# Local attention on one NeuronCore: output projection issued in two parts, negated maxima in PSUM, row-sum reciprocal between the key scalings

## The chip, the core and the metric

The kernel runs on one NeuronCore of one Trainium2 chip. The metric is the device time of one execution in microseconds (us). PE is TensorE, DVE is VectorE, ACT is ScalarE, POOL is GpSimd, SP is SyncE, which issues the DMAs. TensorE's granted clock is given as a fraction of full speed: 1.00 is 2.4 GHz, 0.50 is 1.2 GHz.

## What is computed

The whole program is two blocks of a network on x of 8 x 512 x 128 floats. The change touches only the windowed ("local") attention of the first block's second branch, which runs in six layers, each followed by a feed-forward step:

```python
for i in range(DEPTH):                      # DEPTH = 6
    x = attn_layer(shift_tokens(x), Wqkv[i], q_scale[i], k_scale[i], Wo[i]) + x
    x = ffn_layer(shift_tokens(x), ...) + x

def attn_layer(x, Wqkv, qs, ksc, Wo):       # 16 heads of 64, window 32
    q, k, v = split(x @ Wqkv)               # then by heads
    q = l2norm(q) * qs;  k = l2norm(k) * ksc
    q = q * cos * scale + rotate_half(q) * sin * scale
    k = k * cos * inv   + rotate_half(k) * sin * inv
    sim = where(mask, -max, q @ k.T * 8)    # a query sees its own window of 32 and the one before
    out = softmax(sim) @ v
    return out @ Wo
```

## The kernel before

**Halves and items.** `local_attention` (line 565) works on 16 halves per layer: a half h is one sequence of 512 tokens with 8 of the 16 heads (as 4 places of 2 heads). A half has four items, t = 0 to 3, each 128 query rows by 8 heads by 96 keys. The six layers thus have 96 halves and 384 items. While the items of half h are worked on, the projections, rotations and norms of half g = h + 1 are made beside them. All engines run the same list of steps (line 595) in an order written out by hand, and meet through semaphores alone; each engine is strictly first in, first out.

**One item.** PE adds mask and scores into PSUM banks 0 and 1 (`scores`, line 912). DVE's `negmax` (line 660) reduces them to negated maxima `m.mx` (128 x 8, SBUF, line 663) and multiplies these by the query norms' reciprocals into `m.nm` (line 668). ACT's `exps` (line 814) makes the eight exponentials with their row sums (line 822). DVE's `row_sums` (line 671) takes the reciprocal (line 675), POOL's `normed` (line 728) multiplies the probabilities by it (line 731). One step later PE transposes them (`turn`, line 947), DVE and ACT copy the two halves out of PSUM (lines 681 and 812), and PE multiplies by the values (`values`, line 963); the result is copied into `m.at` by ACT (line 833).

**Beside the items.** In the steps t = 0 to 2 PE makes the eight query and key projections of g (line 864), ACT squares them (line 793), DVE multiplies them by the rotary tables (`rotary`, lines 618 and 622), SP's DMAs swap neighbouring rows, and POOL adds the parts (`rotated`, line 741). In t = 2 PE sums the squares (line 883) and ACT takes the roots (line 799). In t = 3 come the norms: `turn_norms` (PE, line 891), `reciprocal_norms` (DVE, lines 632 to 646, which splits the key norms in three bf16 parts, the last of them at line 645), `turn_parts` (PE, line 898, waits for these parts), `turned_parts` (DVE, line 652), four times `spread` (PE, line 910), which brings the norms' reciprocals to all partitions, and four times `scale` (DVE, line 658), which multiplies the keys by them.

**The output projection.** `project(h)` (line 969) multiplies a finished half by `wo` with eight passes of 512 columns (line 975), and DVE's `add` (line 683, the instruction at 686) adds it to the stream. It is done for half h - 1 at the end of PE's step t = 2 of half h.

**What orders step t = 3.** PE goes: scores, turn of the item before, turn_norms, values of the item before, turn_parts, spread 0 to 3, v_proj, the first two projections of half h + 2, and then step t = 0 of the next half. DVE goes: negmax, the copy of line 681, reciprocal_norms, add, turned_parts, row_sums, scale 0 to 3. These small results go through three PSUM banks in turn (`ring`, line 584); the projection of the half before has place 9 of 16, spread 0 has place 12 and spread 3 has place 15 on the same bank. So spread 0 waits for `add`, and spread 3 waits for the first `scale` (lines 904 to 909).

Of the kernel before, what the change touches and what calls it, by code (L numbers as in the profile page):

```python
# [8 lines left out]
ALU = mybir.AluOpType  # L9
ACT = mybir.ActivationFunctionType  # L10
AX = mybir.AxisListType
# [553 lines left out]
def local_attention(nc, m):  # L565
# [11 lines left out]
    with stage(nc, "loc", "xs", "a", "sq", "t2", "t1", "swap0", "swap1", "swap2", "sum", "ss", "sd", "nt", "rn", "mn",  # L577
# [2 lines left out]
        s_ps, a_ps, pt_ps, pv_ps = m.ps2[0], m.ps[2:5], m.ps[5:7], m.ps[7]  # L580
        v_ps = pt_ps[1]
        scored = s_ps[:, :, 0:PH * KB]

        def ring(g, use):

# [14 lines left out]
        def item(i):  # L600
            return 0 <= i < NI
# [9 lines left out]
        @block.vector  # L611
        def _(dve):
            def rotary(g, n):
                u, z = NU * g + n, n % 2
                dve.wait_ge(s["sq"], u + 1)
                if u >= 3:
                    dve.wait_ge(s[swap(u)], 32 * (u // 3))
                dve.tensor_tensor(m.t2[:, u % 3, :], ring(g, n), m.rot[:, 2 * z + 1, :], ALU.mult)\  # L618
                   .then_inc(s["t2"], 1)
                if u >= 4:  # L620
                    dve.wait_ge(s["sum"], u - 3)
                dve.tensor_tensor(m.t1[:, u % 4, :], ring(g, n), m.rot[:, 2 * z, :], ALU.mult).then_inc(s["t1"], 1)  # L622

            def reciprocal_norms(g):

                rn = m.rnl[:, g % 2, :, :, :].rearrange("p t (e z) x -> p t z e x", z=2)
                rq, rk = rn[:, :, 0, :, :], rn[:, :, 1, :, :]
                part = [m.parts[:, :, k, :].rearrange("p t (e x) -> p t e x", e=2) for k in range(3)]
                dve.wait_ge(s["nt"], g + 1)
                if g >= 2:  # L630
                    dve.wait_ge(s["exp"], KT * (g - 1))
                dve.reciprocal(m.rnl[:, g % 2, :, :, :],
                               ring(g, NU + 2).rearrange("p (t c x) -> p t c x", t=KT, c=4)[:, :, :, 0:4])\
                   .then_inc(s["rn"], 1)
                dve.wait_ge(s["rn"], g + 1)
                if g:
                    dve.wait_ge(s["rt"], g)
                dve.tensor_scalar(part[0], rk, NORM_MAX, None, ALU.min).then_inc(s["part"], 1)
                dve.wait_ge(s["part"], 3 * g + 1)
                dve.scalar_tensor_tensor(out=rk, in0=rk, scalar=NORM_MAX, in1=part[0], op0=ALU.min, op1=ALU.subtract)\  # L640
                   .then_inc(s["mn"], 1)
                dve.wait_ge(s["mn"], 2 * g + 1)
                dve.tensor_copy(part[1], rk).then_inc(s["part"], 1)
                dve.wait_ge(s["part"], 3 * g + 2)
                dve.tensor_tensor(part[2], rk, part[1], ALU.subtract).then_inc(s["part"], 1)
                dve.tensor_scalar(rq, rq, NORM_MAX, None, ALU.min).then_inc(s["mn"], 1)

            def turned_parts(g):
                dve.wait_ge(s["rt"], g + 1)
                if g:  # L650
                    dve.wait_ge(s["bc"], PH * g)
                dve.tensor_copy(m.rnT, ring(g, NU + 3).bitcast(BF16)[0:6 * PH, 0:T]).then_inc(s["rtev"], 1)

            def scale(g, pl):
                key = m.kz[:, place(g, pl), WIN:]
                dve.wait_ge(s["bc"], PH * g + pl + 1)
                dve.wait_ge(s["sum"], NU * g + 2 * pl + 2)
                dve.tensor_tensor(key, ring(g, NU + 4 + pl), key, ALU.mult).then_inc(s["unit"], 1)

            def negmax(i):  # L660
                h, t = divmod(i, KT)
                dve.wait_ge(s["score"], i + 1)
                dve.tensor_reduce(m.mx, scored.rearrange("p a (l k) -> p l a k", k=KB), AX.X, ALU.max, negate=True)\  # L663
                   .then_inc(s["mx"], 1)
                dve.wait_ge(s["mx"], i + 1)
                dve.wait_ge(s["mn"], 2 * (h + 1))
                rq = m.rnl.rearrange("p b t (e z) (j a) -> p b t z j e a", z=2, j=2)[:, h % 2, t, 0, :, :, :]
                dve.tensor_tensor(m.nm[:, i % 2, :].rearrange("p (j e a) -> p j e a", j=2, e=2),  # L668
                                  m.mx.rearrange("p (j e) a -> p j e a", j=2), rq, ALU.mult).then_inc(s["nm"], 1)

            def row_sums(i):
                dve.wait_ge(s["exp"], i + 1)
                if i >= 2:
                    dve.wait_ge(s["norm"], i - 1)
                dve.reciprocal(m.ri[:, i % 2, :], m.rsum[:, i % 2, :]).then_inc(s["ri"], 1)  # L675

            def probs_t(i):
                dve.wait_ge(s["turn"], i + 1)
                if i:
                    dve.wait_ge(s["pv"], 2 * i - 1)  # L680
                dve.tensor_copy(m.pt[0:KB, 0, :], pt_ps[0][0:KB, :]).then_inc(s["ptd"], 1)  # L681

            def add(h):
                here = slice(h // 2 * T, (h // 2 + 1) * T)
                dve.wait_ge(s["wo"], h + 1)
                dve.tensor_tensor(m.xn[:, here], ring(h + 2, NU + 1), m.xn[:, here], ALU.add).then_inc(s["out"], 1)

            for i, h, t, g in steps():
                units = UNITS[t] if g is not None else ()
                early = 2 if t < 2 else 1  # L690
                if item(i):
                    negmax(i)
                if item(i - 1):
                    probs_t(i - 1)
                if units:
                    rotary(g, units[0])
                if t == KT - 1 and g is not None:
                    reciprocal_norms(g)
                if t == KT - 1 and h >= 1:
                    add(h - 1)  # L700
                for n in units[1:early]:
                    rotary(g, n)
                if t == KT - 1 and g is not None:
                    turned_parts(g)
                if item(i):
                    row_sums(i)
                for n in units[early:]:
                    rotary(g, n)
                if t == KT - 1 and g is not None:
                    for pl in range(PH):  # L710
                        scale(g, pl)

        @block.gpsimd
        def _(pool):
# [139 lines left out]
        def _(pe):  # L854
# [111 lines left out]
                                       start=True, stop=True, skip_group_check=True)  # L966
                mm.then_inc(s["pv"], 1)

            def project(h):
                g = h + 2  # L970
                pe.wait_ge(s["atev"], KT * (h + 1))
                if g < NH:
                    pe.wait_ge(s["t1"], NU * g + 7)
                for pl in range(PH):
                    mm = pe.matmul(ring(g, NU + 1), m.wo[:, place(h, pl), :], m.at[:, h % 2, pl, :], start=(pl == 0),  # L975
                                   stop=(pl == PH - 1))
                mm.then_inc(s["wo"], 1)

            proj(0, 0)
            proj(0, 1)  # L980
            for i, h, t, g in steps():
                made = g is not None
                if item(i):
                    scores(i)
                if item(i - 1):
                    turn(i - 1)
                if made and t < 2:
                    proj(g, 3 * t + 2)
                if made and t == 2:
                    sums(g)  # L990
                if made and t == KT - 1:
                    turn_norms(g)
                if item(i - 1):
                    values(i - 1, 0)
                    values(i - 1, 1)
                if made and t < 2:
                    proj(g, 3 * t + 3)
                if made and t == KT - 1:
                    turn_parts(g)
                if made and t < 2:  # L1000
                    proj(g, 3 * t + 4)
                if t == 2 and h >= 1:
                    project(h - 1)
                if made and t == KT - 1:
                    for pl in range(PH):
                        spread(g, pl)
                if made:
                    v_proj(g, t)
                if made and t == KT - 1 and g + 1 < NH:
                    proj(g + 1, 0)  # L1010
                    proj(g + 1, 1)
# [841 lines left out]
def build(nc, d):  # L1853
# [4 lines left out]
    with ExitStack() as ctx:  # L1858
# [3 lines left out]
        def sb(scope, name, shape, dt=F32):  # L1862
            times[name] = times.get(name, 0) + 1
            t = scope.enter_context(nc.sbuf_tensor(f"{name}_{times[name]}", shape, dt))
            return t[tuple(slice(None) for _ in shape)]
# [21 lines left out]
        with ExitStack() as front:  # L1887
# [46 lines left out]
            with ExitStack() as scope:  # L1934
# [6 lines left out]
                with ExitStack() as inner:  # L1941
# [7 lines left out]
                    m.pt = sb(inner, "pt", [64 + WIN, 2, T])  # L1949
                    m.at = sb(inner, "at", [P, 2, HL // 4, T])  # L1950
                    m.nrm = sb(inner, "nrm", [P, T])
                    m.mx = sb(inner, "mx", [P, HL // 4, 2])
                    m.nm = sb(inner, "nm", [P, 2, HL // 2])
                    m.rsum = sb(inner, "rsum", [P, 2, HL // 2])
                    m.ri = sb(inner, "ri", [P, 2, HL // 2])
# [210 lines left out]
```

## Time and profile before

| | |
|---|---|
| device time, median of 3 runs | 6525.99 us (6524.55 to 6531.97) |
| the profiled execution's own time | 6527.21 us |
| its span, first to last instruction | 6525.4 us |
| busy share of the span | PE 81%, ACT 58%, DVE 52%, POOL 32% |
| mean granted PE clock | 0.887 |

The busy share is an average over stages of quite different kinds. The six layers of local attention take most of the span from 540 us to 4890 us; between them lie the feed-forward steps, before them the first attention, behind them the second block. In the timelines, a row is the start, the duration, the engine, the line and the operation, out<-in, the count of instructions that are merged in the row, and in brackets how long the engine had been idle before it and what released it. Matmul ends are modelled, so rows of PE can overlap a little; starts are what to compare.

### The profile page before, as it was taken

To read this page: it belongs to the slowest core of one execution; us is meant where nothing else is said; L and a number is where in the kernel's file an instruction comes from. 1 tells how busy PE (TensorE), PEld (TensorE's weight loads), DVE (VectorE), ACT (ScalarE), POOL (GpSimd) and SP (SyncE) were. 2 spreads that over 40 slices of the span, in tenths; PEclk is the share of its full clock that TensorE was granted. 3 is DMA by queue.
4 is the path that set the end of the run, shared out by engine and by line. 5 is a ranking of instruction groups with operands and counts; after the bars stand their busy time and mean duration, and the time that the engine had idled before them with its cause. 6 is when DMAs were issued, how large, how long until landed. Compare 5 with 4: busy or idle time off the path is not lost. (4 is left out here: it accounts for less than half of the span.)

```text
span 6525.4 us, 133543 instructions
## 1 busy us (share of the span) xinstructions
PE 5282.3 (81%) x49616; PEld 2684.4 (41%) x49616; DVE 3411.1 (52%) x6458; ACT 3770.5 (58%) x10637; POOL 2077.5 (32%) x1681
## 2 busy tenths in 40 slices
PE   7997888888888888788878888888876339989983
PEld 3223444344443444344443444444443115545562
DVE  4225565455645655456545566455546654434432
ACT  3886776377755777367755777467763015545520
POOL 0113443144412444044422444044430024253313
PEclk8999998899989999899989999899988559989996
DMA  0003332132322333133322333033320000000036
GB/s 19 1 1 105 95 100 80 53 101 90 99 63 71 100 95 95 38 98 96 102 73 62 92 99 102 30 105 93 95 86 4 0 32 2 1 3 1 1 106 62
DMA packets 264634, 416.33 MB, mean 64 GB/s; under 512 B 43602, under 2 KB 86121, under 8 KB 262016
## 3 DMA queue, kind: packets, MB, share of 16 engines
q1 hardware_dynamic: 259152, 399.82, 20.2%
q0 software_dynamic: 4784, 7.45, 1.4%
q8 instruction: 408, 6.68, 0.4%
q14 instruction: 290, 2.38, 0.1%
HBM read 53.12 MB, written 11.53 MB: 10 GB/s over the span
## 5 line engine op out<-in xcount | busy, mean ns | idle before, releaser
L822 ACT ACTIVATE pr<-banks,nm,rnl 128x96 f32<-128x96 f32 x3072 | 1276.7, 435 | 45.6 <-DVE nm L668 38.2
L731 POOL TENSOR_TENSOR pr<-pr,ri 128x768 f32<-128x768 f32 x384 | 564.6, 1470 | 1985.2 <-DVE ri L675 1985.2
L864 PE MATMUL banks<-xs,wqkv 128*128 128x512 f32 x1536 | 915.3, 694 | 110.6 <-POOL xs L725 70.9
L663 DVE TENSOR_REDUCE mx<-banks 128x8 f32<-128x768 f32 x384 | 367.7, 957 | 909.6 <-PE banks L931 909.6
L806 ACT ACTIVATE vst<-banks 128x512 f32<-128x512 f32 x384 | 229.4, 597 | 719.3 <-PE banks L874 719.3
L822 ACT ACTIVATION_READ_ACCUMULATOR pr<-banks,nm,rnl 128x1 f32 x3072 | 637.3, 207 | 0.0
L963 PE MATMUL banks<-pt,vb 96*64 96x64 f32 x12288 | 459.4, 230 | 173.7 <-DVE pt L681 173.7
L618 DVE TENSOR_TENSOR t<-banks,rot 128x512 f32<-128x512 f32 x768 | 519.5, 676 | 138.1 <-ACT sqs L793 138.1
L963 PEld LDWEIGHTS banks<-pt,vb 96*64 96x64 f32 x12288 | 405.4, 142 | 420.3 <-DVE pt L681 420.3
L741 POOL TENSOR_TENSOR xq<-xcsd,t 128x512 f32<-128x512 f32 x384 | 488.3, 1272 | 138.6 <-DMA t<-t 137.7
L622 DVE TENSOR_TENSOR xcsd<-banks,rot 128x512 f32<-128x512 f32 x768 | 519.9, 677 | 0.0
L793 ACT ACTIVATE sqs<-banks 128x512 f32<-128x512 f32 x768 | 442.4, 608 | 106.9 <-PE banks L864 106.9
L741 POOL TENSOR_TENSOR kz<-xcsd,t 128x512 f32<-128x512 f32 x384 | 489.9, 1276 | 39.4 <-DMA t<-t 38.8
L864 PEld LDWEIGHTS banks<-xs,wqkv 128*128 128x128 f32 x1536 | 290.6, 218 | 513.9 <-DVE xcsd L622 236.3
L874 PE MATMUL banks<-wqkv,xs 128*128 128x512 f32 x768 | 493.4, 729 | 0.0
L1199 POOL TENSOR_TENSOR pr<-pr,ri 128x256 f32<-128x256 f32 (+3 forms) x256 | 320.3, 1254 | 496.2 <-DVE ri L1235 496.2
L1285 ACT ACTIVATE pr<-banks,nm 128x512 f32<-128x512 f32 (+3 forms) x512 | 265.3, 524 | 259.2 <-DVE nm L1228 258.7
L975 PE MATMUL banks<-at,wo 128*128 128x512 f32 x768 | 380.1, 640 | 4.2 <-ACT at L833 4.2
L812 ACT ACTIVATE pt<-banks 96x512 f32<-96x512 f32 x384 | 230.9, 601 | 236.4 <-PE banks L947 235.8
L1228 DVE TENSOR_REDUCE nm<-banks 128x2 f32<-128x256 f32 (+3 forms) x256 | 210.9, 824 | 271.1 <-PE banks L1369 271.1
L931 PE MATMUL banks<-kz,xq 64*64 64x96 f32 x12288 | 349.7, 252 | 0.0
L675 DVE RECIPROCAL ri<-rsum 128x8 f32<-128x8 f32 x384 | 77.9, 203 | 477.0 <-ACT pr L822 477.0
(291 smaller groups left out, 8832.1 us busy)
## 6 DMA issues: line engine op xcount, KB each, us to landing
t<-t SPq DMA_DIRECT2D x1536, 128.0 KB, 2.1
vb<-vst SPq DMA_DIRECT2D x192, 384.0 KB, 4.3
vb<-vst SPq DMA_DIRECT2D x192, 256.0 KB, 3.6
vb<-vst SPq DMA_DIRECT2D x96, 128.0 KB, 5.0
wqkv<-p_Wqkv SPq DMA_DIRECT2D x7, 1536.0 KB, 8.9
wup<-p_wup SPq DMA_DIRECT2D x16, 512.0 KB, 4.3
rot<-c_rot SPq DMA_DIRECT2D x7, 1024.0 KB, 7.7
vb<-vst SPq DMA_DIRECT2D x96, 64.0 KB, 3.8
```

Source lines behind the costliest of these rows:

```text
L618: dve.tensor_tensor(m.t2[:, u % 3, :], ring(g, n), m.rot[:, 2 * z + 1, :], ALU.mult)\
L622: dve.tensor_tensor(m.t1[:, u % 4, :], ring(g, n), m.rot[:, 2 * z, :], ALU.mult).then_inc(s["t1"], 1)
L663: dve.tensor_reduce(m.mx, scored.rearrange("p a (l k) -> p l a k", k=KB), AX.X, ALU.max, negate=True)\
L731: pool.tensor_tensor(probs, probs, m.ri[:, i % 2, :].unsqueeze(2).to_broadcast([P, 2 * PH, KB]), ALU.mult).then_inc(s["norm"], 1)
L741: pool.tensor_tensor(out, m.t1[:, u % 4, :], m.t3[:, u % 3, :], ALU.add).then_inc(s["sum"], 1)
L793: act.activation(m.sqs[:, n, :], ring(g, n), ACT.Square).then_inc(s["sq"], 1)
L822: last = act.activation(m.pr[:, i % 2, pl, a, :], s_ps[:, a, pl * KB:(pl + 1) * KB], ACT.Exp, bias=m.nm[:, i % 2, 2 * pl + a:2 * pl + a + ...
L864: pe.matmul(ring(g, n), m.wqkv[:, col:col + P], m.xs[:, g // 2 % 2, :], start=True, stop=True)\
L874: pe.matmul(v_ps, m.xs[:, g // 2 % 2, t * P:(t + 1) * P], m.wqkv[:, at:at + PH * P], start=True, stop=True)\
L931: mm = pe.matmul(scored[u * QB:(u + 1) * QB, a, pl * KB:(pl + 1) * KB], m.qr[rows, place(h, pl), at:at + QB], m.kz[rows, place(h, pl), at: ...
L963: mm = pe.matmul(pv_ps[a * HDL:(a + 1) * HDL, pl * P + u * QB:pl * P + (u + 1) * QB], m.vb[0:KB, h % 2, 2 * t + u, hd * HDL:(hd + 1) * HDL ...
L975: mm = pe.matmul(ring(g, NU + 1), m.wo[:, place(h, pl), :], m.at[:, h % 2, pl, :], start=(pl == 0), stop=(pl == PH - 1))
```

## The change

The output projection of half h - 1 is cut in two parts of two places each: the first stays where it was, at the end of PE's step t = 2, the second goes into step t = 3 behind turn_norms, followed at once by turn_parts, which so moves ahead of the values. On DVE, `add` moves behind `turned_parts`, and two of the four `scale` go ahead of `row_sums`. The negated maxima are written to 8 free columns of the score bank in PSUM instead of to `m.mx` in SBUF, which is no longer there. No engine has more or fewer instructions.

```diff
+        maxima = s_ps[:, 0, PH * KB:PH * KB + 2 * PH]
@@ negmax
-                dve.tensor_reduce(m.mx, scored.rearrange("p a (l k) -> p l a k", k=KB), AX.X, ALU.max, negate=True)\
+                dve.tensor_reduce(maxima.rearrange("p (l a) -> p l a", a=2), scored.rearrange("p a (l k) -> p l a k", k=KB), AX.X, ALU.max, negate=True)\
                    .then_inc(s["mx"], 1)
                 dve.wait_ge(s["mx"], i + 1)
                 dve.wait_ge(s["mn"], 2 * (h + 1))
...
-                                  m.mx.rearrange("p (j e) a -> p j e a", j=2), rq, ALU.mult).then_inc(s["nm"], 1)
+                                  maxima.rearrange("p (j e a) -> p j e a", j=2, e=2), rq, ALU.mult).then_inc(s["nm"], 1)
@@ DVE's steps
-                if t == KT - 1 and h >= 1:
-                    add(h - 1)
                 for n in units[1:early]:
                     rotary(g, n)
                 if t == KT - 1 and g is not None:
                     turned_parts(g)
+                if t == KT - 1 and h >= 1:
+                    add(h - 1)
+                if t == KT - 1 and g is not None:
+                    scale(g, 0)
+                    scale(g, 1)
                 if item(i):
                     row_sums(i)
                 for n in units[early:]:
                     rotary(g, n)
                 if t == KT - 1 and g is not None:
-                    for pl in range(PH):
-                        scale(g, pl)
+                    scale(g, 2)
+                    scale(g, 3)
@@ PE
-            def project(h):
+            def project(h, pairs):
                 g = h + 2
-                pe.wait_ge(s["atev"], KT * (h + 1))
-                if g < NH:
-                    pe.wait_ge(s["t1"], NU * g + 7)
-                for pl in range(PH):
+                if pairs[0] == 0:
+                    pe.wait_ge(s["atev"], KT * (h + 1))
+                    if g < NH:
+                        pe.wait_ge(s["t1"], NU * g + 7)
+                for pl in pairs:
                     mm = pe.matmul(ring(g, NU + 1), m.wo[:, place(h, pl), :], m.at[:, h % 2, pl, :], start=(pl == 0),
-                                   stop=(pl == PH - 1))
-                mm.then_inc(s["wo"], 1)
+                                   stop=(pl == PH - 1), skip_group_check=True)
+                if pairs[-1] == PH - 1:
+                    mm.then_inc(s["wo"], 1)
@@ PE's steps
                 if made and t == KT - 1:
                     turn_norms(g)
+                if t == KT - 1 and h >= 1:
+                    project(h - 1, (2, 3))
+                if made and t == KT - 1:
+                    turn_parts(g)
                 if item(i - 1):
                     values(i - 1, 0)
                     values(i - 1, 1)
                 if made and t < 2:
                     proj(g, 3 * t + 3)
-                if made and t == KT - 1:
-                    turn_parts(g)
                 if made and t < 2:
                     proj(g, 3 * t + 4)
                 if t == 2 and h >= 1:
-                    project(h - 1)
+                    project(h - 1, (0, 1))
@@ SBUF
-                    m.mx = sb(inner, "mx", [P, HL // 4, 2])
```

## Rows read from the trace of the kernel before

**Rows 1.** The page: busy time, share of the span and instructions of each engine

```profile
PE 5282.3 (81%) x49616; PEld 2684.4 (41%) x49616; DVE 3411.1 (52%) x6458; ACT 3770.5 (58%) x10637; POOL 2077.5 (32%) x1681
```

**Rows 2.** Stretches: length, PE, PEld, DVE, ACT, POOL busy (count), clock, DMA share, GB/s

```profile
4333.24:4825.47 492.23, 428.14 (x5047) 219.29 (x5046) 296.77 (x572) 357.80 (x1131) 212.74 (x169) 0.94 0.32 97
sum 2948.52, PE 2563.23 PEld 1314.80 DVE 1779.18 ACT 2146.51 POOL 1275.56; mean PE 427.21 PEld 219.13 DVE 296.53 ACT 357.75 POOL 212.59
```

**Rows 3.** Timeline of PE, from the projection of step t = 2 on

```profile
1500.02 3.70 PE L975 MATMUL banks<-at,wo 128*128 128x512 f32 x8
...
1504.51 0.34 PE L919 MATMUL banks<-mlocal,pair 64*128 64x384 bf16 x2
...
1506.18 0.66 PE L891 MATMUL banks<-ident,nrm 128*128 128x128 f32 x4
1507.54 1.15 PE L963 MATMUL banks<-pt,vb 96*64 96x64 f32 x32 [0.71 <-DVE pt L681]
1508.89 0.39 PE L898 MATMUL banks<-ident,parts 128*24 128x128 bf16 x4 [0.20 <-DVE parts L645]
1509.90 0.82 PE L910 MATMUL banks<-rnT,spread 24*128 24x512 bf16 x3 [0.61 <-DVE rnT L652]
1512.56 0.58 PE L910 MATMUL banks<-rnT,spread 24*128 24x512 bf16 x1 [1.85 <-DVE kz L658]
1513.07 2.07 PE L874 MATMUL banks<-wqkv,xs 128*128 128x512 f32 x2
```

**Rows 4.** Stretches of the same half: length, busy by engine, and the granted clock

```profile
1509.90:1512.56 2.66, 0.82 (x3) 0.28 (x4) 0.92 (x3) 1.71 (x9) 0.64 (x1) 0.99 0.00 0
1512.56:1515.92 3.36, 3.36 (x5) 1.37 (x6) 1.65 (x3) 0.73 (x2) 2.05 (x3) 0.50 0.00 0
...
1524.64:1532.80 8.16, 6.99 (x93) 3.60 (x92) 6.42 (x11) 6.44 (x22) 5.27 (x5) 1.00 0.30 115
```

**Rows 5.** Timeline of ACT at the end of step t = 2

```profile
1502.39 0.69 ACT L799 ACTIVATE nrm<-banks,zcol 128x512 f32<-128x512 f32 x1
```

**Rows 6.** Timeline of DVE in step t = 3

```profile
1508.64 0.19 DVE L645 TENSOR_TENSOR parts<-rnl,parts 128x32 bf16<-128x32 f32 x1
...
1508.84 0.68 DVE L686 TENSOR_TENSOR xn<-banks,xn 128x512 f32<-128x512 f32 x1
1509.44 0.40 DVE L652 COPY rnT<-banks 24x512 bf16<-24x512 bf16 x1
1511.64 0.20 DVE L675 RECIPROCAL ri<-rsum 128x8 f32<-128x8 f32 x1 [1.80 <-ACT pr L822]
1511.76 2.44 DVE L658 TENSOR_TENSOR kz<-banks,kz 128x512 f32<-128x512 f32 x4
```

**Rows 7.** Timeline of POOL in steps t = 3 and t = 1

```profile
1504.60 1.27 POOL L741 TENSOR_TENSOR kz<-xcsd,t 128x512 f32<-128x512 f32 x1 [0.28 <-DMA t<-t]
1511.92 1.47 POOL L731 TENSOR_TENSOR pr<-pr,ri 128x768 f32<-128x768 f32 x1 [6.05 <-DVE ri L675]
...
1526.55 1.26 POOL L741 TENSOR_TENSOR kz<-xcsd,t 128x512 f32<-128x512 f32 x1
```

**Rows 8.** Timeline of DVE in step t = 1

```profile
1526.86 0.98 DVE L668 TENSOR_TENSOR nm<-mx,rnl 128x8 f32<-128x8 f32 x1
```

**Rows 9.** Groups of three DVE lines: minimum, median, maximum in ns; first and last start

```profile
L668 DVE TENSOR_TENSOR nm<-mx,rnl x384: 166/168/1254, 548.6 to 4862.1; 128x8 f32<-128x8 f32 x192
...
L622 DVE TENSOR_TENSOR xcsd<-banks,rot x768: 669/677/683, 523.0 to 4822.8; 128x512 f32<-128x512 f32 x192
...
L242 DVE TENSOR_TENSOR sqs<-ident,rsn x72: 691/691/694, 29.5 to 5011.6; 128x512 f32<-128x512 f32 x72
```

**Rows 10.** Timeline of PE: the values in step t = 0 and in step t = 1

```profile
1520.33 1.15 PE L963 MATMUL banks<-pt,vb 96*64 96x64 f32 x32 [0.24 <-DVE pt L681]
...
1528.49 1.15 PE L963 MATMUL banks<-pt,vb 96*64 96x64 f32 x32 [1.05 <-DVE pt L681]
```

**Rows 11.** Group of the values' matmuls: busy, mean ns, and idle time before them

```profile
L963 PE MATMUL banks<-pt,vb 96*64 96x64 f32 x12288 | 459.4, 230 | 173.7 <-DVE pt L681 173.7
```

## The prediction

> **What bounds the kernel now.** I read the page first, then long stretches, then the timeline of one half engine by engine. TensorE is busy for 81% of the span and no other engine for 60% [rows 1]. The six steady parts of local attention (step t = 3 of half 1 to that of half 14, 13 halves in each layer) sum to 2948.5 us, or 37.80 us per half, and PE is busy for 2563.2 of them [rows 2]. So PE idles 385.3/78 = 4.9 us per half. The clock is the second loss: it is 0.94 in the row shown and 0.94 or 0.95 in all six. At 0.945 the same PE work costs 0.055 x 37.80 = 2.1 us per half more than at full clock.
>
> Both losses sit in step t = 3. Its scores start at 1504.51. PE then waits 0.71, 0.20, 0.61 and 1.85 us: 3.37 us in some six [rows 3]. The first wait is for the copy out of PSUM, the second for the split norms, the third for the copy of the turned parts, the last and longest for the first key scaling, because spread 3 wants the bank that spread 0 used. Behind the last wait the clock is 0.50 for 3.36 us, in which PE is busy throughout [rows 4]: v_proj's two passes take 2.07 us [rows 3]. In step t = 1 PE idles 1.17 of 8.16 us and keeps 1.00 [rows 4]. So the fall belongs to the long emptiness of t = 3.
>
> **The project moved.** Its eight passes take 3.54 us from start to the next row's start (3.70 as modelled [rows 3]), so half is 1.78 us, and scores of t = 3 start that much earlier. What they need is there: the square root ends at 1503.08 [rows 5], turn_norms would come at 1504.41. With S for the new start of the scores (old S = 1504.51), turn_norms ends at S + 2.25. The four moved passes fill S + 2.25 to 4.05. The split norms end at 1508.64 + 0.19, which is S + 4.32 [rows 6]; nothing in front of them on DVE moves, so turn_parts starts at S + 4.39 after 0.34 us idle. It takes 0.35, the values 1.1, to S + 5.85. No wait is new here: the copies for the values were ready at S + 3.0.
>
> **add behind turned_parts, two scalings ahead of the reciprocal.** DVE copies the turned parts from S + 4.85 to 5.25, then adds to S + 5.85 (0.68 with an overlap of some 0.08 between DVE instructions) [rows 6]. spread 0 waits for that add; it starts at S + 5.92, where the old one was at S + 5.39 [rows 3]. That is 0.53 later, but the first scaling no longer stands behind the reciprocal, which waited for the exponentials until S + 7.13 [rows 6]. It runs from S + 6.40 to 7.08, and spread 3 starts at S + 7.2, 0.12 behind it as in the old trace, after 0.45 us idle. Old: S + 8.05. This gives 0.85 us. Sum for step t = 3: 1.78 + 0.85 = **2.63 us per half**; the idle of 3.37 becomes 0.34 + 0.07 + 0.45 = 0.86, a difference of 2.5, which agrees.
>
> Who pays: the reciprocal comes behind the second scaling, at S + 7.6 in place of 7.13. POOL's multiplication (1.47 us [rows 7]) ends at about S + 9.35. PE asks for it in the turn of the next step: v_proj starts at S + 7.45, it and two projections take 0.95 + 1.72, scores 1.2, so the turn is at S + 11.3. Slack 1.9 us: cost nothing. SP's DMAs keep their place.
>
> **Maxima in PSUM.** In t = 1 the small multiplication took 0.98 us, from 1526.86 to 1527.84; POOL's addition ran from 1526.55 to 1527.81 [rows 7, 8]. The same instruction takes 0.166 when undisturbed and up to 1.25 [rows 9]. It reads two SBUF operands. L622, which reads one operand in PSUM and one in SBUF, 768 times and often beside POOL, never took more than 683 ns against 677 [rows 9]. So the stretching should vanish. PE sees it in t = 1: 1.05 us wait for the copy behind it, against 0.24 in t = 0 [rows 10]. Of all 173.7 us [rows 11], 90 x 0.71 = 64 are t = 3's (in the sum above), 90 x 2 x 0.24 = 43 remain, some 30 are the last halves' of the layers; 37 are left, 0.41 per half. In t = 2 the exponentials gain as well, but PE doesn't wait for them: nothing.
>
> The price of DVE writing 8 columns to PSUM and reading them back isn't in the trace. Lower bound: 14 ns gained, as L622 against L242, which has both inputs in SBUF (677 and 691) [rows 9]. Upper bound: the small instruction doubles, 0.17 us, in three steps whose copy PE waits for: 84 x 3 x 0.17 = 43 us. I take 0, nearest to L622. The Trainium skill ("VectorE: DVE Perf Modes", the section on the TRN2 errata) speaks against this edit: a VectorE operation with a PSUM source has 120 fixed cycles instead of 58, 65 ns more, an estimate of 16 us over the three steps. Rows 9 show the PSUM-sourced operation 14 ns shorter, so the row decides.
>
> **The clock.** After the change PE's idle in t = 3 is 0.86 us in some five, less than the 1.17 of t = 1, which left the clock at 1.00 [rows 4]. I expect no fall in the steady halves: 2.1 x 78 = 162 us, less some 7 us that fell on idle time: 155.
>
> **The sum.** 78 steady halves: 2.63 x 78 = 205; 0.41 x 78 = 32; clock 155. At the edges, per layer: the last step t = 3 with norms, 2.6 and its v_proj at full clock 1.0; half 0, which has no project to fill the wait (about 2.1 us idle in one piece stays, and with it a fall of the clock), 0.85 for the earlier spread 3, and some 1.7 more, an estimate, if its fall is over 3.4 us sooner; its t = 1, 0.4; the last half, whose project runs partly at the lower clock, 1.8: 8.35 x 6 = 50. Total 442; less 5 for late split norms (rival 2) 437. Against the profiled execution: 6527.2 - 437 = 6090. That execution is 1.2 us above the median of the runs shown, so against the median it is 6089. I say **6089 us**. A measurement of this kernel tells some 0.2%, 13 us, from no change.
>
> **The rivals.** (1) *The clock still falls* once in each half. For it: the spreads and turns between the waits are short, and what remains idle (0.34, 0.45) is still close together. Against: t = 1. It gives back about 1.7 us in each of 84 halves, 143 (1.7 is half of the 3.36 at 0.50 in rows 4): 6232. (2) *The split norms come late.* Since t = 3 starts 1.78 us earlier and POOL's last key addition doesn't, this one ends at 1505.87 [rows 7], S + 3.14 at the new S, and later in other halves; DVE's splitting has two-SBUF-operand instructions from about S + 3.7. A hold of 0.35 us in every half costs 84 x 0.35 = 29, and where the idle time then reaches t = 1's the clock falls in some: 6120 to 6150. In few halves it is my 5 us. (3) *PSUM doesn't free the small multiplication*: 32 lost in the steady halves and 2 at the edges, 6123. (4) *Slower*: the clock at 0.50 not for 3.4 us but for over 10 us more in each half. The whole gain is 437/84 = 5.2 us per half, so it decides from 10.4 us of added low clock, in v_proj, the projections and step t = 0. Price at 12 us: 84 x 0.8 = 67 slower, 6595. Against: every row of t = 0 to 2 with PE as dense as there is at 1.00. (5) *Nothing happens*, because PE at the earlier start meets another wait, such as the copies of v or the square root: 6526. The square root is there 1.3 us before.
>
> **How the numbers follow.** Forecast 0.66, (1) 0.18, (2) 0.06, (3) 0.06, (4) 0.02, (5) 0.02. The forecast alone spans 6050 to 6130: below, if POOL never disturbs and the edges gain more; above, with 43 us for PSUM. The range over the cases goes to 6250 for (1), from 6050: it leaves out (4), (5) and tails. Faster 0.96, same 0.02, slower 0.02.
>
> **What would show it.** Per half 32.6 to 32.9 us between the scores of two steps t = 3. In t = 3: spread 3 about 7.2 us behind the scores, with under 0.6 us idle before it; L898 in front of the values; clock 1.00 through v_proj, whose two passes take 1.02. L668 at one duration under 0.25 us, its PSUM reduction still near 0.96. The values' wait in t = 1 at 0.24. I am wrong if the clock is 0.50 behind spread 3, or if a wait over 0.5 us stands before L898.

## The result, and the profile after

The changed kernel takes 6189.28 us, the median of four runs (6153.64 to 6200.8), against 6528.98 us before: a ratio of 0.9468, with a 95% interval of 0.9428 to 0.9509. The forecast was 6089 with a range of 6050 to 6250, and faster. The size lies inside the range, 100 us above the point; the profiled execution (6194.2 us, span 6192.4) is 333 us shorter than the one before, where 437 were forecast.

The page of the changed kernel, to be held against [rows 1]:

```profile
PE 5210.0 (84%) x49616; PEld 2655.9 (43%) x49616; DVE 3348.5 (54%) x6458; ACT 3743.4 (60%) x10637; POOL 2077.3 (34%) x1681
...
PEclk8998999899989998999989998999986589989996
```

The six steady parts as stretches (same columns as [rows 2]); the first and the fourth layer, and the sum:

```profile
602.21:1037.91 435.70, 408.23 (x5045) 211.75 (x5045) 287.69 (x572) 353.14 (x1131) 212.71 (x168) 0.98 0.36 110
...
2663.37:3107.59 444.22, 416.54 (x5046) 214.69 (x5046) 287.95 (x572) 353.70 (x1131) 212.78 (x168) 0.97 0.36 107
...
sum 2653.06, PE 2487.66 PEld 1283.98 DVE 1726.97 ACT 2121.37 POOL 1276.15; mean PE 414.61 PEld 214.00 DVE 287.83 ACT 353.56 POOL 212.69
```

The 78 halves went from 2948.5 to 2653.1 us: 295 of the 333 us are here. PE's idle time in them went from 385.3 to 165.4, its busy time from 2563.2 to 2487.7. A half is 34.01 us on the mean, but no half has that length: measured from scores to scores of step t = 3, 31 of the 78 take 33.0 to 33.2 us and 47 take 34.6 to 34.8. The first layer has 9 short ones of 13, the others 4 or 6. A half of the short kind, on PE (to be held against [rows 3]):

```profile
1421.54 0.34 PE L923 MATMUL banks<-mlocal,pair 64*128 64x384 bf16 x2
...
1423.21 0.66 PE L895 MATMUL banks<-ident,nrm 128*128 128x128 f32 x4
1423.70 1.88 PE L981 MATMUL banks<-at,wo 128*128 128x512 f32 x4
1425.93 0.39 PE L902 MATMUL banks<-ident,parts 128*24 128x128 bf16 x4 [0.34 <-DVE parts L646]
1426.25 1.15 PE L967 MATMUL banks<-pt,vb 96*64 96x64 f32 x32
1427.51 0.80 PE L914 MATMUL banks<-rnT,spread 24*128 24x512 bf16 x3
1428.76 0.37 PE L914 MATMUL banks<-rnT,spread 24*128 24x512 bf16 x1 [0.44 <-DVE kz L659]
1429.06 1.12 PE L878 MATMUL banks<-wqkv,xs 128*128 128x512 f32 x2
```

With S = 1421.54, turn_parts starts at S + 4.39, spread 0 at S + 5.97, spread 3 at S + 7.22, v_proj at S + 7.52. The forecast had S + 4.39, 5.92, 7.2 and 7.45. The next half is of the other kind. Up to spread 3 it is the same to 0.01 us, then v_proj's two passes take 1.71 in place of 1.12, and the stretches around show the granted clock (the eighth number; 0.50 is 1.2 GHz):

```profile
1428.00:1431.74 3.74, 3.30 (x9) 1.25 (x8) 2.47 (x5) 2.16 (x7) 2.12 (x3) 1.00 0.01 2
1462.46:1465.87 3.41, 3.41 (x5) 1.35 (x4) 1.00 (x2) 1.45 (x3) 1.40 (x1) 0.50 0.03 8
1459.05:1462.46 3.41, 2.85 (x41) 1.75 (x40) 2.56 (x6) 2.58 (x14) 0.07 (x1) 1.00 0.03 5
```

In the 3.41 us at 0.50 PE is busy throughout, which costs 1.7 us: the difference between the two kinds of half. In the 3.41 us in front of it PE had idled no more than 0.56 us. The same stretch of the short half, cut at the same distance from its scores, holds the same work and 0.55 us idle, and the clock stays at 1.00 behind it:

```profile
1426.06:1429.47 3.41, 2.86 (x41) 1.76 (x40) 2.56 (x6) 2.58 (x14) 0.07 (x1) 1.00 0.02 5
1429.47:1432.88 3.41, 3.41 (x40) 1.66 (x38) 1.00 (x2) 2.17 (x4) 2.61 (x3) 1.00 0.21 47
```

Over all 78 halves the medians agree too: in both kinds 0.35 us before turn_parts and 0.44 before spread 3. So what step t = 3 itself holds doesn't decide alone whether the clock falls in it.

DVE in step t = 3 of this long half (scores at 1454.53; to be held against [rows 6]): the copy, the add behind it, two scalings, the reciprocal, two scalings.

```profile
1458.67 0.19 DVE L646 TENSOR_TENSOR parts<-rnl,parts 128x32 bf16<-128x32 f32 x1
...
1459.35 0.41 DVE L653 COPY rnT<-banks 24x512 bf16<-24x512 bf16 x1 [0.40 <-PE banks L902]
1459.69 0.67 DVE L687 TENSOR_TENSOR xn<-banks,xn 128x512 f32<-128x512 f32 x1
1460.91 1.29 DVE L659 TENSOR_TENSOR kz<-banks,kz 128x512 f32<-128x512 f32 x2 [0.56 <-PE banks L914]
1462.12 0.19 DVE L676 RECIPROCAL ri<-rsum 128x8 f32<-128x8 f32 x1
1462.23 1.24 DVE L659 TENSOR_TENSOR kz<-banks,kz 128x512 f32<-128x512 f32 x2
```

The small multiplication by line (minimum, median, maximum; to be held against L668 in [rows 9]), and the values' group on the page (against [rows 11]):

```profile
L669 DVE TENSOR_TENSOR nm<-banks,rnl x384: 166/166/168, 546.9 to 4516.9; 128x8 f32<-128x8 f32 x192
```

```profile
L967 PE MATMUL banks<-pt,vb 96*64 96x64 f32 x12288 | 459.0, 230 | 66.2 <-DVE pt L682 66.2
```

Its maximum fell from 1254 to 168 ns. Before the values PE waits 66.2 us instead of 173.7: 61 us of step t = 3 and 40 of t = 1 are gone, the rest in the last halves.

### The profile page after: what moved, and what is told of

It reads as the page before. It is cut to its first block and busy times, and to the rows that moved or that the text cites. A ratio compares the mean times of both kernels' runs of the same rounds, so it can differ in the third digit from the quotient of the medians.

```text
span 6192.4 us, 133543 instructions
## 1 busy us (share of the span) xinstructions
PE 5210.0 (84%) x49616; PEld 2655.9 (43%) x49616; DVE 3348.5 (54%) x6458; ACT 3743.4 (60%) x10637; POOL 2077.3 (34%) x1681
## 3 DMA queue, kind: packets, MB, share of 16 engines
q0 software_dynamic: 4784, 7.45, 1.4%
## 5 line engine op out<-in xcount | busy, mean ns | idle before, releaser
L868 PE MATMUL banks<-xs,wqkv 128*128 128x512 f32 x1536 | 895.0, 680 | 109.3 <-POOL xs L729 70.1
L664 DVE TENSOR_REDUCE banks<-banks 128x8 f32<-128x768 f32 x384 | 371.2, 967 | 697.4 <-PE banks L935 696.6
L826 ACT ACTIVATION_READ_ACCUMULATOR pr<-banks,nm,rnl 128x1 f32 x3072 | 662.6, 216 | 0.0
L967 PE MATMUL banks<-pt,vb 96*64 96x64 f32 x12288 | 459.0, 230 | 66.2 <-DVE pt L682 66.2
L878 PE MATMUL banks<-wqkv,xs 128*128 128x512 f32 x768 | 452.9, 675 | 0.0
L981 PE MATMUL banks<-at,wo 128*128 128x512 f32 x768 | 394.5, 640 | 4.2 <-ACT at L837 4.2
L443 ACT ACTIVATE tanh<-banks,tbias 128x1024 f32<-128x1024 f32 x256 | 268.6, 1111 | 77.1 <-PE banks L517 77.0
```

What stands on the lines that cost most here:

```text
L664: dve.tensor_reduce(maxima.rearrange("p (l a) -> p l a", a=2), scored.rearrange("p a (l k) -> p l a k", k=KB), AX.X, ALU.max, negate=True)\
L826: last = act.activation(m.pr[:, i % 2, pl, a, :], s_ps[:, a, pl * KB:(pl + 1) * KB], ACT.Exp, bias=m.nm[:, i % 2, 2 * pl + a:2 * pl + a + ...
L868: pe.matmul(ring(g, n), m.wqkv[:, col:col + P], m.xs[:, g // 2 % 2, :], start=True, stop=True)\
L878: pe.matmul(v_ps, m.xs[:, g // 2 % 2, t * P:(t + 1) * P], m.wqkv[:, at:at + PH * P], start=True, stop=True)\
L967: mm = pe.matmul(pv_ps[a * HDL:(a + 1) * HDL, pl * P + u * QB:pl * P + (u + 1) * QB], m.vb[0:KB, h % 2, 2 * t + u, hd * HDL:(hd + 1) * HDL ...
```

## The experiments

Times are medians; a ratio is to the kernel before, timed beside it, with its 95% interval in brackets. A fall is a stretch in which the clock is at 0.50. "Steady" is the sum of the six steady parts, cut as above.

**Maxima in PSUM, alone.** The kernel before with

```diff
+        maxima = s_ps[:, 0, PH * KB:PH * KB + 2 * PH]
-                dve.tensor_reduce(m.mx, scored...
+                dve.tensor_reduce(maxima..., scored...
```

> The kernel before with the negated maxima in PSUM and nothing else. My account: the small multiplication that makes the scaled maxima takes 0.17 us in every item, also beside POOL's additions; PE's wait for the copied probabilities in step t = 1 falls to 0.24 us; 32 to 37 us gained, 6492, if PE sets the pace there. Rival: the placement frees nothing, durations up to 1.2 us stay, 6527. Second rival: the waits go, but the clock falls for as long or longer in each half and gives the saving back, so the halves stay at 37.55 us and the time stays within 15 us of 6527.

6498.1 us, ratio 0.9944 (0.9928 to 0.9961). The size is the first account's (its 32 to 37 us), but in the steady halves the saving goes the way of the second rival. Steady, this kernel (against the sum in [rows 2]):

```profile
606.71:1095.05 488.34, 435.83 (x5046) 220.42 (x5046) 286.73 (x572) 353.73 (x1131) 212.35 (x169) 0.91 0.32 98
...
sum 2930.88, PE 2615.56 PEld 1322.51 DVE 1720.44 ACT 2122.20 POOL 1275.28; mean PE 435.93 PEld 220.42 DVE 286.74 ACT 353.70 POOL 212.55
```

PE idles 315.3 us instead of 385.3, but is busy for 52 us more with the same instructions: the clock went from 0.94 and 0.95 to 0.91. The clock is low for 6.8 us in 73 of the 78 halves, against 20 before. From the eighth on the halves of a layer take 37.55 us; in the kernel before the last four take 37.5 to 37.6. Of 70 us of idle time saved, 18 remain in the steady halves; the rest of what the kernel gained lies outside them and was not followed up.

**Two scalings ahead of the reciprocal, alone.**

```diff
                     turned_parts(g)
+                    scale(g, 0)
+                    scale(g, 1)
                 if item(i):
                     row_sums(i)
...
-                    for pl in range(PH):
-                        scale(g, pl)
+                    scale(g, 2)
+                    scale(g, 3)
```

> The kernel before with two of the four key scalings ahead of the row sums' reciprocal, and nothing else. Counted from the start of the scores of step t = 3, spread 3 starts at 6.7 us instead of 8.05, since the first scaling no longer waits for the exponentials; PE's idle time before it falls from 1.85 to 0.5. That is 1.35 us in each of 90 halves, 121 us: 6405 if the clock falls as before. If idle time in this stretch alone made the clock fall (0.71, 0.20, 0.61 and 0.5 us are left of 3.37), it falls less often and the time is down to 6300.

6483.06 us, ratio 0.9915 (0.9898 to 0.9931): neither 6405 nor 6300. On PE the edit does what it should:

```profile
1495.34 0.87 PE L912 MATMUL banks<-rnT,spread 24*128 24x512 bf16 x3 [0.62 <-DVE rnT L652]
1496.60 0.58 PE L912 MATMUL banks<-rnT,spread 24*128 24x512 bf16 x1 [0.39 <-DVE kz L658]
1497.11 2.07 PE L876 MATMUL banks<-wqkv,xs 128*128 128x512 f32 x2
```

The wait before spread 3 is 0.39 us instead of 1.85. But the clock is low for 6.8 us in 76 of the 78 halves, where the kernel before had 3.4 in 58. Stretches of the same half:

```profile
1497.00:1499.00 2.00, 2.00 (x4) 0.85 (x4) 1.42 (x4) 0.05 (x1) 1.48 (x2) 0.50 0.00 0
1499.00:1501.00 2.00, 2.00 (x4) 0.97 (x3) 0.00 (x0) 1.15 (x3) 1.21 (x2) 0.50 0.01 4
1501.00:1503.00 2.00, 2.00 (x4) 0.33 (x3) 0.00 (x0) 0.89 (x2) 0.00 (x0) 0.55 0.87 174
```

Its halves mostly take 37.3 to 37.6 us again. Idle time fell by 117 us in the steady parts (268.5), busy time rose by 93 (2656.3).

**Both of these together, the projection left where it was.**

> The kernel before with the maxima in PSUM and two scalings ahead of the reciprocal, the projection where it was. At an equal clock the two savings make 1.35 + 0.45 = 1.8 us per half, which would be 6370. Each alone left the halves at 37.55 and came back in the clock. Account of the clock: while the halves still hold a long stretch with some 2 us idle, falls stay; the halves go to 37.55 again (6450 to 6480) or to 34.15 (6240) where one rise comes earlier. Plain addition of the two runs alone: 6538 - 40 - 55 = 6443.

6254.83 us, ratio 0.9585 (0.9566 to 0.9604): the branch of 34.15 us, for which 6240 was expected. Alone the two gave 0.6% and 0.9%, together they give 4.2%. 53 of the 78 halves take 34.15 us, the others 35.7 to 37.3, and in the halves of 34.15 the clock doesn't fall. PE in such a half, and the sum of the steady parts:

```profile
1452.71 1.15 PE L966 MATMUL banks<-pt,vb 96*64 96x64 f32 x32 [0.72 <-DVE pt L682]
1454.06 0.39 PE L901 MATMUL banks<-ident,parts 128*24 128x128 bf16 x4 [0.20 <-DVE parts L646]
1455.07 0.82 PE L913 MATMUL banks<-rnT,spread 24*128 24x512 bf16 x3 [0.61 <-DVE rnT L653]
1456.32 0.37 PE L913 MATMUL banks<-rnT,spread 24*128 24x512 bf16 x1 [0.44 <-DVE kz L659]
1456.63 1.12 PE L877 MATMUL banks<-wqkv,xs 128*128 128x512 f32 x2
```

```profile
sum 2717.55, PE 2469.69 PEld 1279.11 DVE 1726.39 ACT 2116.50 POOL 1274.75; mean PE 411.61 PEld 213.18 DVE 287.73 ACT 352.75 POOL 212.46
```

Four waits of 0.72, 0.20, 0.61 and 0.44 us, 1.97 in all, and v_proj runs at full clock. In the changed kernel 0.34 and 0.44 are left, and in 47 of 78 halves it does not. So the amount of idle time doesn't settle it. That halves of one length follow each other at 37.55 us in kernels that idle 385, 315 and 268 us in their steady parts, and here at 34.15, suggests that it matters as well when the stretch comes; this was not tested by itself.

**The projection cut, alone.** The changed kernel with

```diff
-                if t == KT - 1 and g is not None:
-                    scale(g, 0)
-                    scale(g, 1)
                 if item(i):
                     row_sums(i)
...
-                    scale(g, 2)
-                    scale(g, 3)
+                    for pl in range(PH):
+                        scale(g, pl)
```

and with `m.mx` for `maxima` in `negmax`, as in the kernel before.

> The changed kernel with the reciprocal ahead of all four scalings again and the maxima in SBUF, so what is left is the cut projection with the turned parts ahead of the values and the add behind them. The scores of step t = 3 start 1.78 us earlier, spread 3 at 8.05 us behind them as in the kernel before, with some 1.3 us idle in front of it. 1.78 x 84 = 150 us gained: 6377, with the clock at 0.50 behind spread 3 in every half. If the clock is ruled by idle time as t = 1 suggested (1.17 us in 8 left it at 1.00), it stays at 1.00 in a good part of the halves and the time comes under 6300.

6382.35 us, ratio 0.9763 (0.9747 to 0.978): the 6377 of the plain sum, with errors that cancel. PE waits before turn_parts 81.9 us in 84 halves, 1.08 at the median where 0.34 was assumed, and so the wait before spread 3 is 0.58 rather than 1.3; spread 3 starts 8.05 us behind the scores all the same. A fall of the clock was expected in every half: 22 of the 78 have none, 20 have 3.4 us of it and 36 have 6.8, together 314 us against 334 before. Halves are between 34.2 and 38.0 us.

**The changed kernel with the maxima in SBUF.**

```diff
-                dve.tensor_reduce(maxima.rearrange("p (l a) -> p l a", a=2), scored...
+                dve.tensor_reduce(m.mx, scored...
...
-                                  maxima.rearrange("p (j e a) -> p j e a", j=2, e=2), rq, ALU.mult).then_inc(s["nm"], 1)
+                                  m.mx.rearrange("p (j e) a -> p j e a", j=2), rq, ALU.mult).then_inc(s["nm"], 1)
```

> The changed kernel with the maxima in SBUF again. As forecast, this costs the wait in step t = 1 alone: 34 us, 6223. Second account, from the run with the projection alone (PE's wait for the split norms was 1.08 us at the median, against 0.35 in the changed kernel): with the step t = 3 starting earlier, POOL's additions now fall on DVE's small instructions of that step, since the stretched one in t = 2 makes the last additions later; PE then waits 0.6 to 0.7 us more in front of the turned parts in most halves, and the clock falls in nearly all: 6223 + 55 + 45 = 6320.

6267.31 us, ratio 0.9583 (0.9556 to 0.9609), against 0.9468 and 0.9476 for the changed kernel in its two measurements: some 70 us, twice the 34 forecast and about half of the second account's 131. DVE, POOL and PE in one step t = 3 of it:

```profile
1458.71 0.86 DVE L668 TENSOR_TENSOR nm<-mx,rnl 128x8 f32<-128x8 f32 x1
```

```profile
1458.29 1.27 POOL L744 TENSOR_TENSOR kz<-xcsd,t 128x512 f32<-128x512 f32 x1 [0.49 <-DMA t<-t]
```

```profile
1461.58 0.39 PE L901 MATMUL banks<-ident,parts 128*24 128x128 bf16 x4 [1.04 <-DVE parts L645]
```

The small multiplication ends at 1459.57, with POOL's addition (1459.56). All of DVE's norm work is behind it, and PE waits 1.04 us for that where the changed kernel waits 0.34. Over the kernel PE waits 98.7 us before the turned parts and 105.5 before the values, against 53.8 and 66.2 in the changed kernel: 39 us more before the values, the term that was forecast at 34, and 45 more before the turned parts, in t = 3. (The profiled execution is the slowest of the four, 6299.31 us; they go down to 6247.9.)

```profile
L966 PE MATMUL banks<-pt,vb 96*64 96x64 f32 x12288 | 461.5, 231 | 105.5 <-DVE pt L681 105.5
L901 PE MATMUL banks<-ident,parts 128*24 128x128 bf16 x384 | 38.6, 224 | 98.7 <-DVE parts L645 98.7
```

In the kernel before, POOL's addition ended at 1505.87 [rows 7], ahead of this step's multiplication; the cut projection brings the step 1.8 us nearer.

**The reciprocal first again, in the changed kernel.** The first diff of the projection alone, with the maxima left in PSUM.

> The changed kernel with the reciprocal ahead of all four scalings again, maxima in PSUM. Spread 3 starts 8.05 us behind the scores of step t = 3 instead of 7.2, with 1.3 us idle before it: 0.85 x 90 = 76 us, and the clock falls in every half, not in two of three: another 25 x 1.7 = 45, 6310. Rival, after the two runs in which a saving of 0.4 and of 1.35 us per half left the halves at 37.55: the halves take the nearest length that suits the clock, 34.15, and the loss is under 30 us, 6215.

6277.96 us, ratio 0.9609 (0.9593 to 0.9625), between the two accounts. Halves at full clock mostly take 33.82 us, 0.83 more than 32.99, as worked out (0.85); the others take 35.5 and 36.8. The clock falls in 38 of the 78, fewer than the changed kernel's 47, though PE idles more: against the first account, which had it fall in every half. The wait before spread 3 is 1.27 us at the median.

**The turned parts behind the values again.**

```diff
-                if made and t == KT - 1:
-                    turn_parts(g)
                 if item(i - 1):
                     values(i - 1, 0)
                     values(i - 1, 1)
+                if made and t == KT - 1:
+                    turn_parts(g)
```

> The changed kernel with the turned parts behind the values again; the second half of the projection stays between the norms and the values. The parts are ready 4.33 us behind the scores, the values end at 5.15, so PE no longer waits in front of the parts; but DVE's copy and add come 0.75 us later and PE waits 1.1 us in front of spread 0 instead of 0.1. Spread 3 at 7.95 instead of 7.2: 0.75 x 84 = 63 us, and the clock falls in more halves than two of three: 6270. Rival: the clock stays at 1.00 in more halves, since 0.34 of idle time went: 6200.

6286.95 us, ratio 0.9634 (0.9614 to 0.9654). 17 us above the first account. PE's wait goes where it was expected, 1.19 us for the add before spread 0. 55 of the 78 halves take 35.3 or 36.8 us, since the clock falls in them for 3.4 or 6.8 us, and 23 take 33.66.

**Filling the last gap of the changed kernel.** Three kernels put work where PE idles 0.44 us before spread 3. The first moves v_proj there, which needs nothing from spread 3:

```diff
-                    for pl in range(PH):
+                    for pl in range(PH - 1):
                         spread(g, pl)
                 if made:
                     v_proj(g, t)
+                if made and t == KT - 1:
+                    spread(g, PH - 1)
```

> The changed kernel with v_proj issued between spread 2 and spread 3, so dense passes of 0.95 us stand where PE idled 0.44. Both accounts: the idle goes, 0.44 x 90 = 40 us. Account A (the clock falls for idle time in this stretch, which the trace after puts at 0.12, 0.34 and 0.44 us): no fall in the steady halves, another 80 us, 6075, halves of 32.5 us. Account B (what counts is that the spreads and the values use few rows of the array, or short ones, and not the idle time): falls stay in about two halves of three, 6150.

6073.18 us, ratio 0.9282 (0.9266 to 0.9297): account A. PE, and the steady parts:

```profile
1505.74 0.80 PE L914 MATMUL banks<-rnT,spread 24*128 24x512 bf16 x3
1506.47 1.12 PE L878 MATMUL banks<-wqkv,xs 128*128 128x512 f32 x2
1507.53 0.39 PE L914 MATMUL banks<-rnT,spread 24*128 24x512 bf16 x1
1507.85 1.98 PE L868 MATMUL banks<-xs,wqkv 128*128 128x512 f32 x4
```

```profile
601.61:1026.79 425.18, 403.42 (x5045) 208.13 (x5045) 287.73 (x572) 354.08 (x1131) 212.86 (x168) 1.00 0.37 112
...
sum 2551.53, PE 2420.29 PEld 1249.12 DVE 1727.11 ACT 2124.74 POOL 1277.95; mean PE 403.38 PEld 208.19 DVE 287.85 ACT 354.12 POOL 212.99
```

All 78 halves take 32.7 to 32.9 us at a clock of 1.00. Of 101.5 us saved there, 0.29 x 78 = 23 are the gap and 79 are 47 falls at 1.7.

The second fills the gap with two more bf16 passes of 24 rows, the third with three bf16 passes of 128 rows that nobody reads; both add work:

```diff
+                for _ in range(3 if pl == 2 else 1):
+                    mm = pe.matmul(ring(g, NU + 4 + pl), m.spread[:, pl, :], m.rnT, start=True, stop=True)
```

> The changed kernel with spread 2 issued three times over, the same result each time: two more bf16 passes of 24 rows stand where PE idled 0.44 us before spread 3. No dependence moves, halves are 33.0 us at full clock as before. Account A (idle time of PE in this stretch makes the clock fall): falls are gone or rare, halves of 33.0, 6100, that is the time of the kernel with v_proj ahead plus 0.3 us in each half. Account B (passes of few rows count for little, like idle time): falls in two halves of three, 6190.

```diff
                 if pl == 3:
...
+                    for _ in range(3):
+                        pe.matmul(v_ps[:, 0:PH * KB], m.ident16, m.mlocal[:, 0, :], start=True, stop=True)
                     pe.wait_ge(s["unit"], PH * g + 1)
```

> The changed kernel with three bf16 passes of 128 rows and 384 columns, whose result nobody reads, where PE idled 0.44 us before spread 3. The passes take 0.16 us each, so halves are 33.0 us at full clock, up to 33.1. Accounts A and B agree: no falls, 6100. If falls stay, v_proj moved ahead helped for another reason than by filling this gap.

6130.52 us (ratio 0.9386, 0.9368 to 0.9403) and 6121.63 us (0.9363, 0.9347 to 0.9378). Against the changed kernel's ratio of 0.947 they are some 55 and 70 us faster, though they do more. The dense fill has no fall in its 78 halves (33.1 us, at most 33.5), the sparse fill has 11, the changed kernel 47, while both fills idle the same 132 us in the steady parts. So account A holds for most of it, and 11 falls are left that idle time doesn't account for. The two fills also differ by 0.1 us in the length of a half, so it isn't shown that the rows of the passes make this difference.

**Once more on one chip.**

> The changed kernel with v_proj ahead of spread 3, again, beside the changed kernel itself on the same chip: 6073 within 10 us, a ratio to before of 0.928 to 0.930, 2% below the changed kernel.

> The changed kernel itself: 6150 to 6200. If its spread comes from how many halves keep their clock, its profile's number of falls and its time go together at some 1.7 us each.

v_proj ahead: 6077.24 us, ratio 0.9311 (0.9294 to 0.9329), just above the 0.930 that was expected and 1.7% below the changed kernel. The changed kernel: 6185.87 us (6163.19 to 6206.14), 0.9476 (0.945 to 0.9502), again with 47 long halves in the profile. The two profiled executions have the same number of falls and the same time (6194.2 and 6196.26 us). The other executions have no trace, but each has its mean granted clock: the fastest, 6153.64 us, ran at 0.902, the slowest, 6206.14, at 0.894, and span times clock, which is the span less half of the time at 0.50, lies between 5541 and 5552 us in all nine, though their times are 53 us apart. So most of the spread between executions is time at the low clock; where in the kernel it fell isn't recorded.

## Why the prediction was right, and where its size was off

The forecast was a gain of 437 us and the gain is some 335. The direction and the larger part of the size came from the mechanism that was given. But the forecast's own account spanned 6050 to 6130; 6189 lies inside the stated range only because that was drawn up to 6250 for rival 1.

- **The project moved, add and scalings.** Right, to 0.07 us at every start in step t = 3. The full-clock half is 32.99 us, where 37.80 - 2.63 - 0.41 - 1.99 = 32.77 was implied: 17 us over 78 halves.
- **Maxima in PSUM.** The duration (0.166 us, never more than 0.168) and the wait in t = 1 (0.25 us, forecast 0.24) came out. The bound for PSUM was not needed: the multiplication is no longer than before, and the reduction that writes there takes 967 ns at the median instead of 958: 9 ns, for which nothing was counted. The 65 ns by the Trainium skill's figure (VectorE: DVE Perf Modes, TRN2 errata) didn't appear. That this edit matters in t = 3 too was missed: the text counted t = 1 alone, and the run with the maxima in SBUF costs 70 us, twice the term. In the full change the term was right, since the hold it prevents never arose. Rival 3 falls.
- **Rival 2**, late split norms: it is what happens with the maxima in SBUF; with them in PSUM PE waits 0.35 us at the median, as in the sum.
- **The clock: the step that failed.** "PE's idle in t = 3 is 0.86 us in some five, less than the 1.17 of t = 1, which left the clock at 1.00. I expect no fall in the steady halves." The idle time came out so, and the clock still fell in 47 of 78 halves, at 1.7 us each: 79 us. The prediction's own sign of being wrong, a clock of 0.50 behind spread 3, came true in these 47. With the 17 above this makes 96 of the 97 us that the steady parts fall short (forecast 392, measured 295). One stretch at full clock was taken for a rule about the amount of idle time. The runs show that there is no such rule: halves with the same idle time in the same places fall or don't (0.56 and 0.55 us), and halves with 1.97 us idle in t = 3 ran through at full clock. Filling the last gap took away 36 falls with sparse passes and all 47 with dense ones, so idle time counts, but not alone. What else decides, most likely when the stretch comes, was not isolated. Rival 1, that it falls in each half, was too strong by the 31 short ones; the truth lies between it and the forecast. Rivals 4 and 5 fell: the clock is 0.97 over the steady parts, and no new wait stopped the earlier start.
- **The edges** gave 333 - 295 = 38 us where 50 less a few were expected.

What stays open is why halves of 33.0 and 34.7 us alternate as they do, mostly two long to one short, and fewer long ones in the first layer; whether the start of a layer decides it was not tried.

## What to carry to other kernels

Where TensorE's clock falls once in each turn of a loop, a saving is not always worth its microseconds: 0.9 and 1.5 us less idle time per half shortened the half by 0.2 and 0.3 us alone, and the two edits together by 3.0. So edits that do little one at a time are worth trying together. Look at the granted clock behind each gap, and try to fill the last gap before the dense work with dense work that is ready anyway; moving v_proj by one place gave about a third as much again as the whole change. A small VectorE instruction with both inputs in SBUF at the head of a chain can be held for nearly the whole of a GpSimd instruction (up to 1.25 us, POOL's addition takes 1.27); with one input in PSUM it took at most 0.168 us in all 384 cases.

## What the runs showed that was not expected

- In the changed kernel a clock of 0.50 follows waits of at most 0.44 us each; the stretch shown in front of the fall holds 0.56 us of idle time.
- Less idle time can mean a longer time at the low clock: 3.4 us in 58 of 78 halves before, 6.8 in 76 with the scalings ahead, at nearly the same length of the half (37.6 and 37.5 us at the median).
- Adding matmuls that nobody reads made the kernel 1% faster than the changed one (0.9363 against 0.9468 and 0.9476).
- With the reciprocal first PE idles 66 us more in the steady parts than in the changed kernel (231.7 against 165.4), and the clock falls in fewer halves (38 against 47), though for twice as long in half of them.
